# Attention masks written into PSUM by VectorE ahead of the scores, in place of TensorE's two mask products per pair of slots

## The edit

VectorE writes the masks of the next pair into both banks at the end of its even slot: the first bank after the first slot's exponentials (and after it has read out an up projection, if the slot had one), the second after the second slot's exponentials. The two waits stand in VectorE's own stream, ahead of its next slot. TensorE's pair of mask products stays only for the first pair of each pass; for all others TensorE waits for both writes and adds the scores to what they left. The mask is a 128x256 bfloat16 tile in SBUF, and the write goes to float32 in PSUM.

```diff
+def mask_kind(s):
+
+    t = (s // GROUPS) % TILES
+    return 1 if t % 2 else 2 if t % TPS == 0 else 0
+
+
+def masks_written(h, s):
+
+    return h * (SLOTS // 2 - 1) + s // 2
...
                 if pair:
-                    t = (s // GROUPS) % TILES
-                    kind = 1 if t % 2 else 2 if t % TPS == 0 else 0
                     pe.wait_ge(qkT_ready, N(s) + 2)
-                    if s >= 2:
-                        pe.wait_ge(exp_done, N(s))
-                    if up_item(m - 1) is not None:
-                        pe.wait_ge(fill_read, FILL[h, m - 1])
-                    for b in range(2):
-                        mm(S2[:, b, 0:GH * KEYS], IDB[:, :], MASK[:, kind, :], start=True, stop=False, skip_group_check=True)
+                    if s == 0:
+                        for b in range(2):
+                            mm(S2[:, b, 0:GH * KEYS], IDB[:, :], MASK[:, mask_kind(s), :], start=True, stop=False, skip_group_check=True)
+                    else:
+                        pe.wait_ge(mask_low, masks_written(h, s))
+                        pe.wait_ge(mask_high, masks_written(h, s))
                     scores(s, 0).then_inc(scores_half, 1)
...
+                s = m - LAG_EXP
+                if s % 2 == 0 and slot_active(s) and slot_active(s + 2):
+                    dve.wait_ge(exp_done, N(s) + 1)
+                    if up_item(m) is not None:
+                        dve.wait_ge(fill_read, FILL[h, m])
+                    dve.tensor_copy(S2[:, 0, 0:GH * KEYS], MASK[:, mask_kind(s + 2), :]).then_inc(mask_low, 1)
+                    dve.wait_ge(exp_done, N(s) + 2)
+                    dve.tensor_copy(S2[:, 1, 0:GH * KEYS], MASK[:, mask_kind(s + 2), :]).then_inc(mask_high, 1)
+
```

More of the change, by code:

```diff
@@ L267, in build @@
         wq_high = sem("wq_high"); wq_ready = sem("wq_ready"); w1_high = sem("w1_high"); w1_ready = sem("w1_ready")
-        wvo_half = sem("wvo_half"); scores_half = sem("scores_half"); tab_ready = sem("tab_ready")
+        wvo_half = sem("wvo_half"); scores_half = sem("scores_half"); mask_low = sem("mask_low"); mask_high = sem("mask_high"); tab_ready = sem("tab_ready")
         xT_full = sem("xT_full"); xT_high = sem("xT_high"); xT_low = sem("xT_low")
```

## The computation

```python
def attn_layer(x, Wqkv, qs, ksc, Wo):          # 16 heads of 64, windows of 32 rows
    q, k, v = split heads of (x @ Wqkv)
    q = rotary(l2norm(q) * qs); k = rotary(l2norm(k) * ksc)
    out = local_attention(q, k, v)
    return out @ Wo

def local_attention(q, k, v):
    w = WINDOW
    ...                                          # bk2, bv2: own window and the one before it
    mask = (it < jb) | (it > jb + w) | (jb == -1)
    sim = jnp.einsum('bhwie,bhwje->bhwij', bq, bk2) * QK_SCALE
    sim = jnp.where(mask, -jnp.finfo(sim.dtype).max, sim)
    attn = jax.nn.softmax(sim, -1)
    out = jnp.einsum('bhwij,bhwje->bhwie', attn, bv2)
```

## Baseline

| | us |
|---|---|
| median of 3 runs | 3548.05 |
| lowest, highest | 3544.98, 3554.92 |
| profiled execution, its own time | 3542.43 |
| profiled execution, span | 3540.6 |
| TensorE (PE) busy | 3341.7 (94%) |
| TensorE weight load (PEld) busy | 2618.5 (74%) |
| VectorE (DVE) busy | 2879.5 (81%) |
| ScalarE (ACT) busy | 2769.6 (78%) |
| GpSimd (POOL) busy | 2369.9 (67%) |

### One profiled run, no edit

The page is one execution under the profiler, slowest core; times in us unless marked ns, Lnnn a source line. Parts: engine busy times, 40 slices in busy tenths (PEclk is TensorE's granted clock), DMA queues, the critical chain, the costliest instruction groups (busy, mean ns, idle before and its releaser), DMA issues.

```text
span 3540.6 us, 175222 instructions
## 1 busy us (share of the span) xinstructions
PE 3341.7 (94%) x72227; PEld 2618.5 (74%) x72227; DVE 2879.5 (81%) x8445; ACT 2769.6 (78%) x10046; POOL 2369.9 (67%) x3082
## 2 busy tenths in 40 slices
PE   5999999999999999999668999999999999999997
PEld 4777777777777777777446777777777777777775
DVE  6887888887888888887457887888888888888885
ACT  3887887887888788788226887887888888888885
POOL 6786786786686677675006876776776776776672
PEclk8999999999999999999899999999999999999999
DMA  3001000100100100100001001001001001000000
GB/s 89 17 8 33 20 12 21 31 11 21 30 14 21 29 14 20 32 14 9 4 3 39 14 15 30 17 18 30 17 17 30 18 17 30 17 15 14 11 10 18
DMA packets 167543, 73.27 MB, mean 21 GB/s; under 512 B 117720, under 2 KB 164320, under 8 KB 166752
## 3 DMA queue, kind: packets, MB, share of 16 engines
q1 hardware_dynamic: 166752, 62.07, 7.1%
HBM read 35.81 MB, written 1.05 MB: 10 GB/s over the span
## 4 chain that ended last, share of the span: by engine, by line
PE 68%; ACT 17%; POOL 6%; issue 5%; DVE 3%; DMA 0%; SPq 0%; POOLq 0%; DVEq 0%; ACTq 0%
PE b_v L643 14%; PE b_out L619 8%; ACT PR L751 7%; PE b_s L578 7%; PE b_t L554 7%; PE b_qk L509 5%; PE b_qk L510 3%; PE b_qk L511 3%; PE b_pt L538 3%; PE b_pt L543 3%; PE b_s L659 3%; POOL QKR L436 3%; PE b_s L600 2%; ACT GS L806 2%; PE b_t L564 2%
## 5 line engine op out<-in xcount | busy, mean ns | idle before, releaser
L751 ACT ACTIVATE PR<-b_s,BIAS,RN 128x64 f32<-128x64 f32 x3072 | 1210.3, 423 | 37.3 <-DVE BIAS L894 35.3
L436 POOL TENSOR_TENSOR QKR<-QKC,QKS 128x512 f32<-128x512 f32 x768 | 986.0, 1284 | 14.7 <-DVE QKS L917 14.0
L643 PE MATMUL b_v<-WVO,XTF 128*32 128x128 f32 x24576 | 837.1, 275 | 5.9 <-issue 4.2
L735 ACT ACTIVATE VR<-b_v 128x512 f32<-128x512 f32 x724 | 448.4, 619 | 466.2 <-PE b_v L643 466.1
L643 PEld LDWEIGHTS b_v<-WVO,XTF 128*32 128x32 f32 x24576 | 665.8, 110 | 46.8 <-issue 6.4
L751 ACT ACTIVATION_READ_ACCUMULATOR PR<-b_s,BIAS,RN 128x1 f32 x3072 | 692.3, 225 | 0.0
L430 POOL TENSOR_TENSOR PR<-PR,RSUM 128x256 f32<-128x256 f32 x768 | 471.9, 614 | 317.2 <-DVE RSUM L968 316.9
L915 DVE TENSOR_TENSOR QKC<-b_qk,TABC 128x512 f32<-128x512 f32 x768 | 526.6, 686 | 70.1 <-POOL QKR L436 42.4
L447 POOL TENSOR_TENSOR XTL<-XTF,XTH 128x128 fp32r<-128x128 f32 x192 | 87.9, 458 | 685.3 <-ACT XTH L787 600.6
L760 ACT ACTIVATE SQ<-b_qk 128x512 f32<-128x512 f32 x768 | 482.8, 629 | 53.5 <-PE b_qk L511 53.2
L955 DVE TENSOR_REDUCE SS<-SQ 128x8 f32<-128x512 f32 x768 | 519.1, 676 | 0.0
(11 more groups left out here) (142 smaller groups left out, 5963.5 us busy)
## 6 DMA issues: line engine op xcount, KB each, us to landing
WQR<-wqkv SPq DMA_DIRECT2D x48, 256.0 KB, 3.2
XSA<-X SPq DMA_DIRECT2D x384, 32.0 KB
XSA<-X SPq DMA_DIRECT2D x384, 31.8 KB
WVT<-wvt SPq DMA_DIRECT2D x12, 512.0 KB, 4.5
WO<-wo SPq DMA_DIRECT2D x12, 512.0 KB, 5.7
XSA<-X SPq DMA_DIRECT2D x336, 0.2 KB
W<-w SPq DMA_DIRECT2D x12, 341.0 KB, 3.3
W<-w SPq DMA_DIRECT2D x12, 128.0 KB
```

Source lines behind the costliest of these rows:

```text
L436: pool.tensor_tensor(QKR[:, n % QKR_RING, :], QKC[:, n % 2, :], QKS[:, n % 2, :], ALU.add).then_inc(rot_added, 1)
L643: last = mm(VPS[i * WIN:(i + 1) * WIN, w * P:(w + 1) * P], XTF[:, T % XTF_RING, w * WIN:(w + 1) * WIN], WVO[:, i, g, :], start=True, stop= ...
L751: e = A(PR[:, s % 4, :, i, :], S2[:, s % 2, i * KEYS:(i + 1) * KEYS].rearrange("p (a b) -> p a b", a=2), ACT.Exp, bias=BIAS[:, s % 2, i:i ...
```

## Forecast, written ahead of the run

The prediction took TensorE, busy 94% of the span, to bound the kernel. Of 122 us off TensorE nearly all is waited away, and 20 to 30 us of new waits come on top: 3570 us, range 3490 to 3650 us.

## Timing with the edit

The edit cost 2.6% of the run time.

The change makes the kernel slower. Its median is 3642.01 us (4 runs, 3636.15 to 3658.98) against 3551.49 us for the kernel before (4 runs on the same chip). The ratio is 1.0259, with a 95% interval of 1.0231 to 1.0288, or about 92 us.

The account below looks back on a forecast made before the run.

Parts of the forecast that it names:

- at most 122 us could go: On TensorE, taking two mask products of 0.32 us from each of 382 pairs frees at most 122 us (3.4%).
- Nearly all of it is waited away: Ahead of the scores, TensorE loses nearly all of the 122 us again, because the scores now wait for VectorE.
- Behind an up projection the gain is nil: In three pairs of four, VectorE's readout and two mask writes let scores start near 2523.35, against 2523.39 before: no gain.
- In a pair without an up projection: In one pair of four, VectorE's next slot starts 1.9 us later, maxima 0.9 us late; a third showing adds 29 us.
- VectorE's own work grows by 252 us: On VectorE, the mask writes add 382 x 0.66 us, to near 88% of the span, making dense stretches tighter.
- The other side: TensorE usually reaches the scores later, VectorE's slack absorbs the writes; half of 122 us arrives, near 3485 us; faster: chance 0.31.

## Afterwards

### Why the kernel became slower: right in direction, too small in size

The main cause is that the scores of every pair came to stand in one row behind VectorE, and that this row is longer than the two mask products that it replaced. From the start of VectorE's readout of an up projection to the start of the next scores it took 1.61 us before and 1.80 us after, on average over 264 places. Rebuilt piece by piece, each a difference of ratios to the kernel before times 3550 us:

| piece | us |
|---|---|
| two mask products of each pair taken out | -84 |
| two operations of 256 columns added at the end of VectorE's even slot | +61 |
| VectorE waits for both slots' exponentials ahead of them | +30 |
| TensorE's scores wait for both operations | +58 |
| VectorE waits for the end of its own readout of an up projection ahead of them | +33 |
| sum | +98 |
| the change, measured | +92 |

Each piece is uncertain by about 10 to 14 us, and sum and measurement agree within that. The pieces depend on the order in which they are put together. The 61 us of VectorE's work were only 24 us with the products still in TensorE's stream, and the scores' wait cost 28 us where no exponentials stood in the row and 58 us where they did. The table is one path through them; each piece but the first costs tens of us, and none is the cause alone.

In one sum, read from the traces: from the start of the up projection's last product to the start of the next scores it took 2.04 us before and 2.29 us after, on average. There are 264 such places, so 264 x 0.25, about 67 us of the 92 us, lie on this way. The remaining 25 us are near the 24 us that VectorE's work cost in the complete kernel, where it left this way at 2.05 us. That they are the same loss is not shown.

Point by point:

- **TensorE bounds the kernel, and at most 122 us could go: 382 pairs at the 0.32 us from the start of the mask products to the start of the scores.** The ceiling was too high. Taking the products out alone gave 84 us. The scores start 0.10 us later behind the transposes than the mask products did, so that a pair got back 0.22 us and not 0.32 us, and 382 x 0.22 us are the 84 us. TensorE's idle time at this place did not grow (27 us with the products, 29 us without).
- **Nearly all of it is waited away.** Right, and it is why the kernel did not become faster: TensorE now idles 191.6 us ahead of the scores for the second mask write.
- **Behind an up projection the gain is nil: scores at 2523.35 instead of 2523.39.** This is the step that was mis-sized, and it carries most of the miss. The prediction counted 1.44 us from the readout's start to the scores. The changed kernel took 1.75 us in a pair of this kind, where the kernel before took 1.48 us: a loss of 0.27 us and no nil. The pair that the prediction read was a short one; the average loss is 0.19 us from the readout and 0.25 us from the up projection. The terms were the readout, 0.67 us counted and 0.85 us measured; the first mask write to the second, 0.33 us counted and 0.34 us measured; the second write to the scores, about 0.44 us counted and 0.56 us measured, its own 0.42 us and 0.14 us to TensorE's start. The first of them is the wait for VectorE's own readout, which stands in the diff and which the prediction did not price; added by itself to a kernel that lacked only it, it cost 33 us. The intervals with an up projection, 265 of 382, grew by 72 us together and not by nothing.
- **In a pair without an up projection the second exponentials hold up VectorE's next slot by 1.9 us, so that it is 0.9 us late at the maxima, of which a third shows: 29 us.** The mechanism is there: VectorE stands idle for 0.78 us ahead of the second mask write in one such pair, and for 69.6 us in all. The sizes were too large: in that pair the next slot began 1.33 us later, and the maxima came 0.5 us later behind the scores' start. The 117 intervals without an up projection grew by 18 us, less than the 29 us. The two waits added by themselves, with no scores behind them, cost 30 us over all pairs, and with them in place the scores' wait cost 58 instead of 28 us. So most of what they cost does not show in the pairs without an up projection.
- **VectorE's own work grows by 252 us and makes dense stretches tighter.** Its busy time grew by 247 us. The prediction gave this no term of the sum. It has one of 24 to 61 us: VectorE comes late to the next maxima, and ScalarE's exponentials wait for them, 143.7 us with the work against 42.8 us without it.
- **The other side, that TensorE usually reaches the scores later than in the pairs read, that slack absorbs the writes and half of the 122 us arrives.** The first part is so: 1.61 us from readout to scores on average, against the 1.48 us read. It was not enough. In the changed kernel VectorE has almost no slack ahead of the maxima: idle for 6.4 us there by the trace, where it was 62.3 us.

The predicted 3570 us were 22 us above the kernel before, and the measured loss is 92 us. The direction was right, and so was its ground, that the scores now wait for VectorE. The sum was a quarter of the loss, and it put the loss into the pairs without an up projection, while most of it lies in the others. That 3642 us are still under the 3650 us at which the range ended owes more to the width of the range than to a term of the sum.

### What to carry to other kernels

Work moved off the engine that bounds a kernel gains only if its result comes earlier than the engine would have made it: lay out the row of waits from the last common event to the point of use on both sides, with every wait in the diff as a term, a wait of an engine for its own last instruction too. An operation added to an engine with 19% of idle time is not free when the same engine stands in a loop with two others; its idle time may all lie in waits for one of them. A wait for another engine put at the end of an in-order slot delays everything behind it, also what does not need its result. And what an instruction gives back when it is taken out is the distance between its two neighbours with and without it, and not the distance from its start to the next one's: here 0.22 us and not 0.32 us.

### What the runs showed of the hardware

- A VectorE operation with no wait ahead of it starts before the one in front has ended in the records: 0.67 us behind the start of a readout of 512 columns that lasts 0.75 us (2561.03 and 2561.70). Made to wait for that readout's completion it started 0.85 us behind it in the changed kernel and 0.88 us in the kernel with reductions (medians of 264 places; 0.67 us is the median without the wait). The wait for its own completion thus costs about 0.2 us each time. The Trainium skill, "Perfetto Trace Analysis", section "Optimizing Scalar/DVE Operations", says that the later part of a profiled latency, the acknowledgement of the write, overlaps with the next instruction. The trace shows such an overlap, of 0.08 us, in the free case and a gap of 0.10 to 0.13 us in the waiting one; which part of the operation overlaps it does not show. The Trainium skill, "VectorE: DVE Perf Modes", section "The DRAIN you can't avoid", has a chain of copies that took the same time with a semaphore after each as with one at its end. Here a wait ahead of the next operation was added, and it was not free: with it the kernel took 33 us more. The measurement decides.
- A write of 256 columns from bfloat16 in SBUF to float32 in PSUM took 0.42 us, and a reduction of 256 float32 columns within SBUF 0.41 us; the kernel with reductions in place of the writes took 1.0278 of the kernel before, and the one with writes 1.0259, which is the same within their intervals. Where the operation reads and writes made no difference that could be seen here.
- From the start of VectorE's last operation to the first product of TensorE that waited for it, 0.55 to 0.56 us passed, with the operation 0.41 to 0.42 us long: about 0.14 us from end to start.
- Two products of 256 bfloat16 columns stood between float32 transposes and the small float32 score products. From their start to the scores' start it was 0.32 us, but without them the scores came only 0.22 us sooner behind the transposes (0.53 us against 0.75 us in one pair of each kernel, 0.20 against 0.42 us by the medians from the last product ahead).
